# Keys loaded feature-major from the host and split in place, instead of transposed on TensorE

### What is the reference?

```python
qh = layernorm(x) split in heads;  kh = vh = ctx split in heads
scores = einsum('bhqd,bhkd->bhqk', qh, kh) / sqrt(16)
scores = where(|q - k| > 64, -inf, scores)
x = x + (softmax(scores) @ vh) @ W_proj.T + b_proj
h = layernorm(x)
x = x + (silu(h @ wg.T) * (h @ wu.T)) @ wd.T
```

### Which lines change?

The host lays `ctx` out a second time, by feature and slot, each feature repeated for the four slots (8 groups of 128 x 512 f32). Each group is loaded with a DMA of its own (`ctxT`); ScalarE casts it to f16 with a scale per partition that is 1 in the low slots and 0 in the high ones (`khigh`), and one subtraction to f16 gives all four slots (`kslots`): GpSimd makes it for the groups of batch 0, VectorE for those of batch 1. `stack` and the turn keep q alone. The cast and remainder of k in token-major form are gone. Around this some work moves: loads are ordered anew, the first layer norm's root is taken per tile, the values and the bias are handled later on GpSimd, the turn of group 3 goes into iteration 0, and the filler counts are 14 and 3 in place of 18 and 2.

```diff
-FILL_START, FILL_STEP = 18, 2
+FILL_START, FILL_STEP = 14, 3
-        kparts = sb("kparts", [P, NT, HEADS, 3, DH], F16)
-        stack = sb("stack", [P, G, 2, 2, T], F16)
+        stack = sb("stack", [P, G, 2, T], F16)
+        ctxT = sb("ctxT", [P, G, 2, T], F32)
+        khigh = sb("khigh", [P, G, 2, T], F16)
+        kslots = sb("kslots", [P, G, 2, T], F16)
+        is_low = sb("is_low", [P, 1], F32)
...
         def k_of(g, c, j):
-            return stack[rows(c), g, 1, j]
+            return kslots[rows(c), g, j]
...
+                x_load(0)
+                k_load(0)
+                k_load(1)
+                x_load(1)
+                k_load(2)
+                k_load(3)
                 sp.wait_ge(s_nc, 1)
+                ctx_load(0)
+                k_load(4)
+                sp.wait_ge(s_nc, 2)
+                k_load(5)
+                ctx_load(1)
+                sp.wait_ge(s_nc, 3)
+                k_load(6)
+                sp.dma_start(bias[:], bias_in.partition_broadcast(P)).then_inc(ld_bias, 16)
+                sp.wait_ge(s_nc, 4)
+                k_load(7)
                 sp.dma_start(wpT[:], wp_in).then_inc(ld_wp, 16)
...
+                def k_slots(g):
+                    pool.wait_ge(s_kh, g + 1)
+                    nc.gpsimd.tensor_tensor(kslots[:, g], ctxT[:, g], khigh[:, g], ALU.subtract).then_inc(s_k, 1)
...
+                k_slots(0)
+                k_slots(1)
                 pool.wait_ge(s_half, 1)
                 pool.wait_ge(s_va1, 1)
                 nc.gpsimd.tensor_tensor(rstd1[:, QT:NT], var1[:], neghalf[:], ALU.pow).then_inc(s_rs1, 1)
-                k_low(1)
+                k_slots(2)
                 for i in range(QT, NT):
...
-                values(0)
-                values(1)
+                k_slots(3)
...
                     mask(g, GROUP if g < G - 2 else 2)
+                    if g < B:
+                        values(g)
...
+                def k_high(g):
...
+                    act.wait_ge(ld_k[g], 16)
+                    nc.scalar.activation(khigh[:, g], ctxT[:, g], ACT.Copy, scale=is_low[:]).then_inc(s_kh, 1)
...
                     exps(g, range(0, 2))
+                    if g == 0:
+                        q_high(3)
                     exps(g, range(2, GROUP))
+                    if 1 <= g and g + 3 < G:
+                        k_high(g + 3)
...
                 norm1(0)
                 norm1(1)
-                k_low()
                 q_low(0)
                 q_low(1)
...
                     max_outer(g)
                     if g + 2 < G:
                         stacking(g + 2)
+                    if g < G - 1 and g >= NG - 1:
+                        k_slots(g + 1)
...
-                    for s, parts in ((1, kparts), (0, qparts)):
-                        for q in range(QT):
+                    for q in range(QT):
+                        pe.wait_ge((s_ql0, s_ql1)[b], q + 1)
...
+                    if g < NG:
+                        pe.wait_ge(s_k, g + 1)
+                    else:
+                        pe.wait_ge(s_k1, g - NG + 1)
...
                     if k == 0:
                         turn_parts(2)
+                        turn_parts(3)
...
-                    if k + 2 < G:
+                    if 1 < k and k + 2 < G:
                         turn_parts(k + 2)
```

More of the change, by code:

```diff
@@ L64, in build_program @@
     ctx_in = dram("ctx", [P, NT, D], F32)
+    ctxT_in = dram("ctx_by_feature", [P, G, 2, T], F32)
     wp_in = dram("wp", [P, DT, D], F32)
@@ L134, in build_program @@
         ld_c = [sem(f"ctx_loaded{b}") for b in range(B)]
+        ld_k = [sem(f"k_loaded{g}") for g in range(G)]
         ld_wp, ld_bias = sem("proj_loaded"), sem("bias_loaded")
@@ L141, in build_program @@
         s_st1, s_mv1, s_std1, s_va1, s_rs1, s_xn1 = sem("stats1"), sem("mv1"), sem("std1"), sem("var1"), sem("rstd1"), sem("normed1")
-        s_qh, s_ql0, s_ql1, s_kh, s_kl, s_kl0 = sem("q_high"), sem("q0_low"), sem("q1_low"), sem("k_high"), sem("k1_low"), sem("k0_low")
+        s_rs0 = sem("rstd0")
+        s_qh, s_ql0, s_ql1, s_kh, s_k, s_k1 = sem("q_high"), sem("q0_low"), sem("q1_low"), sem("k_high"), sem("k_slots0"), sem("k_slots1")
+        s_low = sem("is_low_ready")
         s_tn, s_stack, s_stackA = sem("turned"), sem("stacked"), sem("groups1_2_stacked")
@@ L173, in q_of @@
         def q_of(g, c, j):
-            return stack[rows(c), g, 0, j]
+            return stack[rows(c), g, j]
         def k_of(g, c, j):
-            return stack[rows(c), g, 1, j]
+            return kslots[rows(c), g, j]
         def bank_turn(g):
-            return psum[:, (TURN, STS[2], STS[1])[g] if g < 3 else TURN, :].bitcast(F16)
+            return psum[:, (TURN, STS[2], STS[1])[g] if g < 3 else TURN, 0:T].bitcast(F16)
         def bank_st(n):
@@ L210, in _, with x_load, ctx_load, k_load @@
             def _(sp):
-                for b in range(B):
+                def x_load(b):
                     t = slice(b * QT, (b + 1) * QT)
                     sp.dma_start(X[:, t, :], x_in[:, t, :]).then_inc(ld_x[b], 16)
+                def ctx_load(b):
+                    t = slice(b * QT, (b + 1) * QT)
                     sp.dma_start(ctxs[:, t, :], ctx_in[:, t, :]).then_inc(ld_c[b], 16)
-                sp.wait_ge(s_nc, 1)
+                def k_load(g):
+                    sp.dma_start(ctxT[:, g], ctxT_in[:, g]).then_inc(ld_k[g], 16)
+                x_load(0)
[4 more added lines that the diff above has]
+                k_load(3)
+                sp.wait_ge(s_nc, 1)
+                ctx_load(0)
[8 more added lines that the diff above has]
+                k_load(7)
                 sp.dma_start(wpT[:], wp_in).then_inc(ld_wp, 16)
-                sp.dma_start(bias[:], bias_in.partition_broadcast(P)).then_inc(ld_bias, 16)
                 for i in range(NT):
@@ L236, in _ @@
                 nc.gpsimd.memset(negT[:], 0.0).then_inc(s_zero_n, 1)
[L238 to L242, removed]
+                pool.wait_ge(s_pick, 2)
+                nc.gpsimd.memset(vals[:, :, :, DH:VW], 1.0).then_inc(s_ones_v, 1)
+                def k_slots(g):
+                    pool.wait_ge(s_kh, g + 1)
+                    nc.gpsimd.tensor_tensor(kslots[:, g], ctxT[:, g], khigh[:, g], ALU.subtract).then_inc(s_k, 1)
                 def weights(i, half):
@@ L252, in values @@
                     nc.gpsimd.tensor_copy(vals[:, t, :, 0:DH], ctxs[:, t].rearrange("p q (h d) -> p q h d", d=DH)).then_inc(s_vals, 1)
-                pool.wait_ge(s_ql0, QT)
-                nc.gpsimd.memset(vals[:, :, :, DH:VW], 1.0).then_inc(s_ones_v, 1)
+                k_slots(0)
+                k_slots(1)
                 pool.wait_ge(s_half, 1)
@@ L285, in _ @@
                     mask(g, GROUP if g < G - 2 else 2)
+                    if g < B:
+                        values(g)
                     if g < 6:
                         weights(g // 2, g % 2)
-                    if g < 4:
-                        if g == 0:
+                    if 2 <= g < 6:
+                        if g == 2:
                             pool.wait_ge(s_xn1, NT)
                             pool.wait_ge(ld_bias, 16)
-                        add_bias(g)
+                        add_bias(g - 2)
                 root2(0)
@@ L303, in _, with root @@
                 nc.scalar.activation(warm[:], eps[:], ACT.Sqrt).then_inc(s_warm, 1)
[L305 to L313, removed]
+                def k_high(g):
+                    if g == 0:
+                        act.wait_ge(s_low, 3)
+                    act.wait_ge(ld_k[g], 16)
+                    nc.scalar.activation(khigh[:, g], ctxT[:, g], ACT.Copy, scale=is_low[:]).then_inc(s_kh, 1)
+                def root(i):
+                    act.wait_ge(s_mv1, i + 1)
+                    nc.scalar.activation(std1[:, i:i + 1], mv1[:, i, 1:2], ACT.Sqrt, bias=eps[:]).then_inc(s_std1, 1)
                 def stacking(g):
                     act.wait_ge(s_tn, g + 1)
-                    nc.scalar.activation(stack[:, g].rearrange("p s j t -> p (s j t)"), bank_turn(g), ACT.Copy).then_inc(s_stackA, 1)
+                    nc.scalar.activation(stack[:, g].rearrange("p j t -> p (j t)"), bank_turn(g), ACT.Copy).then_inc(s_stackA, 1)
                 def q_high(i):
@@ L351, in hidden_high @@
                     nc.scalar.activation(hh[:, b, j, lo:hi], hf[:, n % GU_BUF, lo:hi], ACT.Copy).then_inc(s_hh, 1)
-                root()
+                root(0)
+                root(1)
                 k_high(0)
@@ L356, in _ @@
                 q_high(1)
+                k_high(1)
                 act.wait_ge(s_warm, 1)
@@ L359, in _ @@
                 stacking(1)
-                k_high(1)
+                k_high(2)
                 stacking(2)
+                k_high(3)
                 q_high(2)
-                q_high(3)
                 for g in range(G):
@@ L388, in _ @@
                 nc.vector.memset(neghalf[:], -0.5).then_inc(s_half, 1)
+                nc.vector.memset(is_low[:], 0.0).then_inc(s_low, 1)
```

(48 more changed lines are left out.)

### What does the profiler show before the change?

How to read it: one execution, slowest core, us unless ns; L and a number is a source line. 1 busy time by engine, 2 the same in 40 slices (tenths; PEclk the granted TensorE clock), 3 DMA queues, 4 the chain that set the end, 5 groups by cost and what they waited for, 6 DMA issues and landing times.

```text
span 73.8 us, 2668 instructions; the slowest of 8 cores (72.1 to 73.8 us)
## 1 busy us (share of the span) xinstructions
PE 62.7 (85%) x952; PEld 46.6 (63%) x952; DVE 45.6 (62%) x108; ACT 37.8 (51%) x87; POOL 33.4 (45%) x68
## 2 busy tenths in 40 slices
PE   0899979789769999998798899678998999999830
PEld 0899967466546666565464566365886878889500
DVE  0726979997926767676583505667483963468760
ACT  3405969564445655655505654477127284465600
POOL 4800055596989397979293850120007373300000
PEclk9999999999999999999999999999999999999998
DMA  0394000065043524544342500000000000002203
GB/s 0 66 369 134 0 0 9 0 111 116 0 47 68 77 39 24 91 31 84 22 85 27 88 0 0 0 0 0 9 0 0 0 0 0 4 9 71 71 24 118
DMA packets 2316, 3.31 MB, mean 45 GB/s; under 512 B 256, under 2 KB 1664, under 8 KB 2304
## 3 DMA queue, kind: packets, MB, share of 16 engines
q0 software_dynamic: 864, 1.18, 12.4%
q1 hardware_dynamic: 1440, 1.97, 9.1%
HBM read 3.80 MB, written 0.52 MB: 59 GB/s over the span
## 4 chain that ended last, share of the span: by engine, by line
PE 70%; issue 10%; DVE 9%; POOL 3%; ACT 3%; DVEq 0%; POOLq 0%; ACTq 0%
PE psum L765 14%; PE psum L785 10%; PE psum L704 7%; PE psum L778 6%; PE psum L739 5%; PE psum L680 4%; PE psum L588 4%; PE psum L628 3%; PE psum L684 2%; PE psum L609 2%; PE psum L622 2%; PE psum L655 2%; DVE neg L427 2%; PE psum L719 2%; PE psum L725 1%
## 5 line engine op out<-in xcount | busy, mean ns | idle before, releaser
L326 ACT ACTIVATE probs<-psum 128x384 f32<-128x384 f32 x32 | 13.9, 488 | 6.7 <-PE psum L684 6.5
L273 POOL TENSOR_SCALAR_AFFINE_SELECT probs<-probs 128x256 f32<-128x256 f32 (+2 forms) x32 | 14.2, 477 | 5.8 <-ACT probs L326 5.8
L785 PE MATMUL psum<-ident 128*128 128x128 f32 x40 | 7.9, 382 | 2.2 <-POOL ident L230 2.2
L431 DVE TENSOR_REDUCE neg<-psum 128x4 f32<-128x768 f32 x8 | 7.6, 955 | 3.0 <-PE psum L629 3.0
L785 PEld LDWEIGHTS psum<-ident 128*128 128x128 f32 x40 | 7.5, 292 | 2.2 <-issue 2.1
L296 POOL TENSOR_TENSOR hl<-hf,hh 128x256 f16<-128x256 f32 x6 | 4.0, 669 | 10.4 <-DVE var L459 7.4
L346 ACT ACTIVATE gs<-psum 128x256 f32<-128x256 f32 (+1 forms) x13 | 4.8, 367 | 7.2 <-PE psum L765 6.9
L477 DVE SCALAR_TENSOR_TENSOR hf<-psum,gs 128x256 f32<-128x256 f32 (+1 forms) x13 | 5.1, 402 | 4.2 <-ACT gs L346 4.1
L330 ACT ACTIVATE heads<-psum 128x256 f32<-128x256 f32 x8 | 3.1, 384 | 8.9 <-PE psum L704 8.9
L704 PE MATMUL psum<-probs,vals 128*32 128x192 f32 x128 | 6.7, 330 | 0.6 <-POOL probs L273 0.3
L778 PE MATMUL psum<-wdT,hh 128*128 128x256 f16 x24 | 5.9, 272 | 0.7 <-issue 0.3
(11 more groups left out here) (95 smaller groups left out, 148.8 us busy)
## 6 DMA issues: line engine op xcount, KB each, us to landing
X<-x SPq DMA_DIRECT2D x2, 256.0 KB, 4.3
ctxs<-ctx SPq DMA_DIRECT2D x2, 256.0 KB, 4.5
out<-yo SPq DMA_DIRECT2D x4, 128.0 KB, 1.9
wgT<-wg POOLq DMA_DIRECT2D x2, 192.0 KB, 3.6
wuT<-wu POOLq DMA_DIRECT2D x2, 192.0 KB, 3.5
wdT<-wd POOLq DMA_DIRECT2D x2, 192.0 KB, 3.5
wpT<-wp SPq DMA_DIRECT2D x1, 256.0 KB, 3.2
bias_all<-bias SPq DMA_DIRECT2D x1, 128.0 KB, 3.8
```

The costliest lines, as they stand in the source:

```text
L273: nc.gpsimd.affine_select(out=p, in_=p, compare_op=ALU.is_ge, fill=0.0, base=base, pattern=[[0, size], [step, n]], channel_multiplier=cm). ...
L326: nc.scalar.activation(probs[:, n], bank_st(n)[:, 0:2 * BAND], ACT.Exp, scale=DH ** -0.5).then_inc(s_P, 1)
L431: nc.vector.tensor_reduce(max_into(g, 1), psum[:, INNER:INNER + 2, 0:2 * BAND].rearrange("p c (j k) -> p c j k", j=2), AX_X, ALU.max, nega ...
L785: mm(psum[:, SUMS, 0:P], ident[:], ident[:], start=True, stop=True)
```

### How fast was the old version?

| what | before |
|---|---|
| time, median of 3 runs | 75.27 us (74.85 to 75.32) |
| profiled execution: its time, its span on the slowest core | 75.35 us, 73.8 us |
| TensorE (PE) busy | 62.7 us, 85% of the span |
| VectorE (DVE) busy | 45.6 us, 62% |
| ScalarE (ACT) busy | 37.8 us, 51% |
| GpSimd (POOL) busy | 33.4 us, 45% |
| chain that ended last, by engine | PE 70%, issue 10%, DVE 9%, POOL 3%, ACT 3% |
| granted TensorE clock, cores | 0.990 to 0.998 |

### What happened to the run time?

Run time went up by 5.7%.

The changed kernel is slower: 80.11 us (median of 6 runs, 79.45 to 82.02) against 75.19 us (74.85 to 75.64), a ratio of 1.057 with a 95% interval of 1.049 to 1.065. Ratios and their intervals leave out executions of either kernel that ran disturbed at a lower clock; medians and ranges take in all.

A forecast was written before the change was run, and what follows sets the result against it. A serial chain was taken to bound the kernel until 13.43 us, then nearly full TensorE with a turn on the chain per group; 1.3 us (start) plus about 1.1 us (groups) made 2.4 us, giving 72.9 us, range 71.6 to 74.6.

The forecast's parts named there:

- The slots of batch 1 on VectorE: In the groups: making slots (0.69 us), with next scores waiting behind both maxima, gives back about half of 1.1 us.
- The start: Before the first turn of maxima: k's remainder goes, stack copy and first turn halve, GpSimd's slots hidden; 1.3 us gained.
- The turns: In the groups: group 3's turn moves into iteration 0, about 0.5 us; four later turns halve, 0.28 us each.
- The rival named in the prediction: Eight groups' scores or sums wait half a microsecond longer: 4 us lost, about 76.4 us; slower by over 1%: 0.07.
- Nothing behind the attention changes: After the attention: the prediction claimed no change in time there.

### Why was the prediction wrong?

I forecast 72.9 us and measured 80.11 us. The main cause of the loss lies in the three steps between the turns of maxima (TensorE's transposition of a group's maxima, once a group) of groups 3 and 6: at the full TensorE clock they take 14.2 us in place of 11.45 us, and 16.7 us on the slowest core, whose clock fell to a mean of 0.81 there. In these steps TensorE waits 2.1 to 2.8 us, depending on the core, for VectorE's subtraction that makes the k slots of batch 1. Behind that wait stands a second one that it hides, most likely for TensorE's own instructions, whose transfer the new k loads of batch 1 delay: at the turn of maxima of group 5, it is at most 0.53 us in this kernel and 1.1 to 2.7 us once the subtractions are gone. With the subtractions alone left out the kernel took 79.4 us, with these loads alone left out 79.8 us, and with both left out 76.1 us, where most of the loss is gone (ratio to before 0.996, interval 0.989 to 1.004; the median over all executions is 0.8 us above before).

**The slots of batch 1 on VectorE, forecast to give back half of a gain.** This is the step that failed most. I had them in a loop behind both maxima, priced them at 0.69 us less what the smaller copy saves (it fell from 0.69 to 0.42 us), and took only half of the 1.1 us of the shorter turns for lost. Two things were missed. First, the subtraction is queued behind the copy of the stack, which waits for TensorE's turn of parts, and that turn stands late in TensorE's iteration, behind the sums and the transposed scores. So the loop holds most of an iteration of TensorE, and then copy and subtraction, part of them with TensorE idle. The copy serves the group after the next, the slots already the next one, so the copy has an iteration to spare and the slots have none; making the slots one group earlier was not tried. With the subtractions moved ahead of the copy, TensorE's waits for slots vanished on five of eight cores, and the kernel took 78.6 us, with 0.5 to 1.6 us of the second wait in their place. Second, the subtraction took up to 1.77 us beside GpSimd's work. With GpSimd's bias addition left out and its copy of the values moved a group later, the subtraction took 0.68 us in groups 5 and 6, the waits fell from 2.6 to 1.5 us on a core at the full clock and the time to 77.7 us. The fourth subtraction also held up VectorE's division, for which TensorE then waited 0.9 us: the step to group 7 took 5.49 us in place of 4.94.

**The clock, not thought of at all.** TensorE at 0.99 of its clock before left no doubt that it would stay there. The change puts waits into a stream that had been nearly full: 2.1 to 2.8 us in three steps, where before no idle stretch of TensorE from its first matmul to 45 us was over 0.6 us. In the profiled execution five of the eight cores fell to half speed between 25 and 37 us and two at the start, at 10.5 and 12.2 us, and the slowest of eight sets the time. With four filler matmuls in each of the three waits the clock stayed at 1.00 there on all cores, at a cost of about 0.3 us; but two cores had lost their clock at the start and were the slowest, with 77.7 and 78.3 us, and the kernel took 80.0 us. How much of the time the clock alone is worth stays open for that reason. In the profiled execution of the changed kernel 3.4 us lie between the fastest core (74.7 us) and the slowest (78.1 us): 2.5 us arose in the three steps, and 1.3 us stood there before, at the first turn of maxima, with the clock still full on both; the step to group 7 gives 0.5 us of that back.

**The start, forecast to bring 1.3 us.** It brought nothing: the first turn of maxima came at 12.8 us in the median of the cores, before as after. The step that failed is that GpSimd's subtractions for groups 0 and 1 were counted as hidden beside the layer norm. They ran beside VectorE's two remainders of q, which took 1.5 to 2.5 us in place of 0.75 us. With a memset in place of these subtractions (and without batch 1's slots and loads) the remainders took 0.76 to 0.82 us and the turn came at 11.86 us: the gain is 0.96 us, somewhat less than the 1.3 forecast.

**The turns, forecast to bring 0.5 us in iteration 1 and 0.28 us in each of four groups.** A turn on the chain did fall, from 0.56 to 0.34 us, and the step from the turn of maxima of group 2 to that of group 3 fell from 3.72 to 3.44 us (core 0 of both kernels). But the first step, without the turn of group 3, took 3.35 us in place of 3.17, so the 0.5 us did not come. Core 0 of the kernel after, in that step:

```profile
14.05 0.87 ACT L359 ACTIVATE probs<-psum 128x384 f32<-128x384 f32 x2 [1.45 <-PE psum L730]
...
14.69 0.32 PE L726 MATMUL psum<-negT,pick 64*128 64x192 f16 x3 [0.65 <-ACT probs L359]
```

On all eight cores TensorE waits 0.65 us here, ahead of the second half of the transposed scores, until the first exponential has read the PSUM bank that they use next. Before, the turn of group 3 stood in this place (0.56 us): it filled a wait, and taking it out laid the wait bare.

Later turns gave little more. With the subtractions and loads of batch 1 and GpSimd's first two subtractions all out, the three steps together took 11.27 us on core 0 in place of 11.45. Two of them hold a turn: the second fell from 3.82 to 3.65 us, and the first stayed at 3.78, with a wait of 0.2 us for an exponential in it. ScalarE is 2.3 us longer busy in these steps with the new casts (0.72 us each), which I take for the likelier reason of that wait; it was not tested by itself.

**The rival named in the prediction** had the slots make scores wait half a microsecond longer in each of eight groups, for 76.4 us, through late masks on GpSimd and late maxima on VectorE. The direction was right, and so was one of its two engines; but the scores waited for the slots themselves, in three groups, mostly 0.5 to 1.2 us each, with the second wait behind them and the clock on top. I gave slower a chance of 0.07.

**Nothing behind the attention changes:** this held. From the turn of group 7 to the end it is 33.65 us before (core 0) and after (core 7).

### What carries over to other kernels?

Work taken off the busiest engine is only worth what the step loses, and a replacement on another engine must be placed by what stands ahead of it in that engine's queue, not only by its length: here 0.69 us behind a copy that waits for TensorE cost more than the transposes that it saved. When taking one limiter away changes nothing, take it away together with the next one: either of two waits alone left almost the whole loss here. And a new wait in a nearly full TensorE stream has to be priced at the lower clock too, on the slowest of eight cores.

### What did the runs show of the hardware?

- VectorE's two-input subtraction and GpSimd work that reads SBUF do not run side by side. A remainder of q took 0.41 us alone and 1.18 to 1.38 us beside GpSimd's 1.15 us subtraction; two took 0.76 us beside a memset. The slots took 0.68 us alone and up to 1.4 us beside GpSimd's copy; with the subtractions ahead of the stack copy, one took 2.40 us while GpSimd's masks and its copy followed each other, and ended 0.56 us behind the copy. In the Trainium skill, the page "SBUF — State Buffer", section "Who interferes with whom", states that a VectorE instruction with two SBUF inputs contends with a GpSimd instruction that reads SBUF and not with one that only writes; these runs agree, memset included.
- An instruction transfer of 16 KB can hold TensorE up when data loads fill the DMA engines: 1.1 to 2.7 us on all eight cores, with TensorE going on 1.57 to 1.75 us behind the transfer's end, and 1.0 us or less with 1 MB of loads less (the DMA engines' busy share from 26 to 30 us: 0.83 to 0.98 over the cores, and 0.39 to 0.82 without). That it is TensorE's instructions is inferred from these times.
- The granted clock fell on single cores behind short waits, and what decides it is not shown. In one core of the kernel after, TensorE was busy for 2.08 of the 5 us from 7 to 12 us and had a mean clock of 0.57 from 12 to 16 us, while it was busy for 3.92 of 4 us; another, busy for 2.50 of the same 5 us, kept 1.00 there. The longest single idle stretch of the first ahead of its fall was 1.46 us. The Trainium skill's page "TensorE: Matmul & The Clock Gate", section "What's actually happening", knows two levels, 1.2 and 2.4 GHz; by these levels, a mean of 0.57 is an estimated six sevenths of the stretch at the lower.
